# Sequences 4 and 5 of a transformer block sorted by expert each alone instead of as a pair

**Trace summary.** How to read it: one execution, slowest core, us unless ns; L and a number is a source line. 1 busy time by engine, 2 the same in 40 slices (tenths; PEclk the granted TensorE clock), 3 DMA queues, 4 the chain that set the end, 5 groups by cost and what they waited for, 6 DMA issues and landing times.

```text
span 861.6 us, 14443 instructions
## 1 busy us (share of the span) xinstructions
PE 635.8 (74%) x4715; PEld 441.9 (51%) x4715; DVE 482.0 (56%) x1294; ACT 331.2 (38%) x770; POOL 333.4 (39%) x531
## 2 busy tenths in 40 slices
PE   3087669579597959597979788696879887878660
PEld 1032324444363648455856566465647675667560
DVE  6368447457373738274746667475537762265342
ACT  0002327255232625354435445353336545522230
POOL 8003216125147512142275633241645642545304
PEclk9557789799797979899979899898989999888985
DMA  1572232230226362625154643443265655643761
GB/s 55 97 193 56 35 49 58 33 47 21 58 69 144 97 130 76 115 66 139 51 131 132 155 121 107 84 140 65 80 162 158 183 146 159 174 123 109 209 166 49
DMA packets 76969, 91.38 MB, mean 106 GB/s; under 512 B 9696, under 2 KB 60256, under 8 KB 75360
## 3 DMA queue, kind: packets, MB, share of 16 engines
q1 hardware_dynamic: 72800, 82.06, 38.8%
q0 software_dynamic: 4096, 8.40, 3.6%
HBM read 67.95 MB, written 22.09 MB: 104 GB/s over the span
## 4 chain that ended last, share of the span: by engine, by line
PE 35%; DMA 21%; DVE 14%; issue 13%; POOL 10%; SPq 4%; ACT 2%; POOLq 0%; DVEq 0%; ACTq 0%
DMA stack<-parts_scratch 15%; PE ps L802 7%; PE ps L675 4%; PE ps L708 4%; PE ps L814 4%; PE ps L648 4%; POOL rows_in L474 4%; DMA parts_scratch<-parts 4%; PE ps L694 3%; PE ps L671 3%; POOL yg L484 3%; DVE negmax L881 2%; SPq L354 2%; PE ps L734 1%; DVE gate L1005 1%
## 5 line engine op out<-in xcount | busy, mean ns | idle before, releaser
L881 DVE TENSOR_REDUCE negmax<-ps 128x1 f32<-128x384 f32 (+3 forms) x352 | 215.4, 638 | 179.9 <-PE ps L675 171.3
L462 POOL TENSOR_SCALAR_AFFINE_SELECT probs<-probs 128x256 f32<-128x256 f32 (+1 forms) x320 | 115.6, 365 | 330.1 <-ACT probs L526 327.7
L526 ACT ACTIVATE probs<-ps 128x512 f32<-128x512 f32 x320 | 186.4, 597 | 131.2 <-PE ps L694 126.2
L671 PE MATMUL ps<-mask_bf,ident_bf 128*128 128x128 bf16 (+2 forms) x352 | 95.4, 271 | 116.1 <-DMA stack<-parts_scratch 77.7
L675 PE MATMUL ps<-stack 96*128 96x512 bf16 (+3 forms) x512 | 141.8, 336 | 0.0
L694 PE MATMUL ps<-stack 99*128 99x384 bf16 (+3 forms) x512 | 127.6, 314 | 1.6 <-ACT probs L526 1.2
L671 PEld LDWEIGHTS ps<-mask_bf,ident_bf 128*128 128x128 bf16 x352 | 36.1, 102 | 173.3 <-DMA stack<-parts_scratch 80.5
L802 PE MATMUL ps<-xgT,w_tile 128*128 128x128 f32 x792 | 115.1, 292 | 9.6 <-issue 5.8
L802 PEld LDWEIGHTS ps<-xgT,w_tile 128*128 128x128 f32 x792 | 107.1, 206 | 14.9 <-issue 8.5
L1005 DVE SCALAR_TENSOR_TENSOR gate<-th,ps 128x256 f32<-128x256 f32 x131 | 54.4, 415 | 87.5 <-ACT th L583 68.7
L583 ACT ACTIVATE th<-ps 128x256 f32<-128x256 f32 x131 | 50.2, 383 | 130.1 <-PE ps L802 106.6
(11 more groups left out here) (114 smaller groups left out, 745.2 us busy)
## 6 DMA issues: line engine op xcount, KB each, us to landing
w_tile<-in_experts SPq DMA_DIRECT2D x99, 384.0 KB
stack<-parts_scratch SPq DMA_DIRECT2D x96, 128.0 KB
rows_out<-y_routed SPq DMA_DIRECT2D x99, 64.0 KB
parts_scratch<-parts SPq DMA_DIRECT2D x8, 768.0 KB, 4.5
xg<-rows_in SPq DMA_DIRECT2D x21, 256.0 KB
rows_in<-zeros SPq DMA_DIRECT2D x2, 1472.0 KB, 26.0
x_t<-in_x SPq DMA_DIRECT2D x8, 256.0 KB
x_r<-in_x SPq DMA_DIRECT2D x8, 256.0 KB, 6.6
```

The lines of the kernel that those rows point to most:

```text
L462: pool.affine_select(out=area, in_=area, compare_op=ALU.is_ge, fill=0.0, base=0, pattern=pattern, channel_multiplier=-1).then_inc(masked, 1)
L526: act.activation(probs[:, (s * NB + v) % PRING, :], ps[:, SC + v % 2, :], ACT.Exp, scale=SCALE).then_inc(exp_done, 1)
L671: pe.matmul(diagonal, ident_bf[:, :], mask_bf[:, :].rearrange("p (o s) -> p o s", o=1).broadcast_to([P, n, P]), start=True, stop=False, sk ...
L881: dve.tensor_reduce(negmax[:, h0:h0 + n, i], unit[:, :, 0:(i + 1) * P], AX_X, ALU.max, negate=True).then_inc(m_free, 1)
```

**Starting point.**

| | before |
|---|---|
| time, median of 3 runs | 862.11 us (856.9 to 864.63) |
| profiled execution, its time | 863.43 us |
| its span | 861.6 us |
| PE busy | 635.8 us (74%), 4715 matmuls |
| DVE busy | 482.0 us (56%) |
| ACT busy | 331.2 us (38%) |
| POOL busy | 333.4 us (39%) |
| DMA | 91.38 MB, mean 106 GB/s |
| routed steps | 99 |

**Reference program.**

```python
x = _layernorm(x + attn(x, Wq, Wk, Wv, Wo))            # x: (8, 512, 128)
sg = jnp.einsum('td,sdh->tsh', xf, sw1)
su = jnp.einsum('td,sdh->tsh', xf, sw3)
shared_out = jnp.einsum('tsh,shd->td', silu(sg) * su, sw2)
logits = xf @ router_w.T + experts_bias
rw, sel = jax.lax.top_k(logits, 2)
cw = (one_hot(sel, 8) * softmax(rw)[..., None]).sum(axis=1)
g = jnp.einsum('td,edh->teh', xf, w1)                  # H = 256
u = jnp.einsum('td,edh->teh', xf, w3)
moe_out = jnp.einsum('te,teh,ehd->td', cw, silu(g) * u, w2)
x = _layernorm(x + moe_out + shared_out)
```

**Patch.** Sequences 4 and 5 are groups of their own. The tables that the program derives from SORTED follow: the number of groups goes from 5 to 6, the number of routed steps from 99 to 106 (23 + 23 + 15 + 15 + 15 + 15). The begins of the groups, in slots, go from 108, 188, 268, 308, 348 to 108, 188, 228, 268, 308, 348; so the 23 steps of sequences 2 and 3 are put on 40 slots instead of 80, 15 steps of sequence 4 stand on slots 228 to 268, and 15 of sequence 5 on slots 268 to 308, where the 23 of the pair were.

```diff
-SORTED = [[0, 1], [2, 3], [4, 5], [6], [7]]
+SORTED = [[0, 1], [2, 3], [4], [5], [6], [7]]
```

**Forecast.** TensorE was taken to set the pace, fully in some stretches. Added steps at 16 us, less 13 us for steps that leave, gave plus 3 us: 865 us, with 8 in 10 between 853 and 877.

**Outcome.** Run time went up by 3.3%.

The changed kernel takes 892.19 us (median; 888.13 to 895.59), 1.0331 times the kernel before (95% interval 1.029 to 1.0372). It is slower by 3.3%, some 29 us. The ratio and the 29 us rest on fast executions alone, which put the kernel before at some 863.6 us on this comparison, so they differ a little from the medians' own difference. The profiled executions differ by 31.1 us (892.7 against 861.6 us of span).

What follows compares the result with a forecast made beforehand.

Steps and rivals of the forecast that it cites:

- the added steps fill idle time of TensorE: Stretches from the projection of sequence 3 to that of 5: 13.5 added steps at 1.2 us each cost 16 us.
- The low price: Slots of sequences 4 and 5 before: 6.6 more steps cost only 1.9 us, 0.3 us each, filling idle time.
- 13 us back: Stretches from the projection of sequence 5 to that of 7: 6.5 steps leave where TensorE was full, at 2.0 us.
- The strongest slower case: Steps of sequences 2 and 3 fill TensorE as the pair's did; every added step 2.0 us: plus 14, 876 us.
- the 23 steps on half the slots: Steps of sequences 2 and 3, in the strongest way to a slower kernel: they fill TensorE as the pair's did.
- DMA was at half load: DMA queues: the extra weight loads find DMA at half load; no cost was added for them.
- The part behind the last output projection: Tail behind sequence 6: it keeps its steps; no change in time was added for it.
- The counts of moved steps: From projection 3 to 5, some 6.6 and 6.9 steps more; in the two stretches up to 7, 3.1 and 3.4 fewer.

**Why the prediction was wrong.**

The main cause of the 3.3% is the steps that the change puts where each costs more than TensorE needs for it, foremost between the output projections of sequences 4 and 5. (A stretch runs from one sequence's output projection to the next one's.) There 16 steps (routed and shared) became 23, and the stretch grew from 89.0 to 110.5 us, 21.5 of the 31.1 us between the profiled executions. With 8 of the steps in that stretch left out and all else of the change kept, the stretch took 94.4 us, 2.0 us less for each step, and the kernel 872.19 us, ratio 1.0104 instead of 1.0331, which is 2.4 us a step (1.5 to 3.4, an estimate from the intervals); TensorE's own busy time for a step was 1.7 us of it (13.4 us for 8). With all 23 steps kept and the gathers of sequences 2, 3 and 4, with the sums and norms behind them, put later, the stretch took 109.1 us, so the added steps make up most of its growth even without the moved gathers.

Point by point:

- The prediction said that the added steps fill idle time of TensorE and cost 1.2 us each, 16 us for 13.5 of them. This is the step that failed, and the larger miss. The two stretches that gained 13 steps grew by 29.9 us, 2.3 us each. TensorE was busy 20.6 us longer in them, and its idle time did not shrink but went from 34.1 to 43.5 us. From 4 to 5 TensorE's wait for the load of the stacked query and key parts fell (14.7 to 8.3 us), but not by the steps: with 8 of them left out it was 2.7 us, and with all of them and the gathers put back late 16.5 us. Waits for VectorE (4.0 and 2.5 us) and for the x load (3.1 us) were new.
- The low price was drawn from two neighbouring stretches of the kernel before, where 6.6 more steps were said to cost 1.9 us. The trace has 16 and 21 steps there, 5 more, and the stretches differed in other work and waits too: the first had 14.7 us of waiting for the stacked parts and the second none, and GpSimd was busy 25.7 and 47.3 us. So the difference was no price of a step.
- The prediction took 13 us back for the 6.5 steps that leave the stretches from 5 to 7, at TensorE's full 2.0 us. This failed as well. Six steps left, TensorE's busy time fell by 9.4 us, and the stretches shortened by 5.1 us. With 7 more steps left out just there the time fell by about 0.8%, 7 us, which is not clear of the noise. What sets the pace there instead is not shown. A possible reading of the two traces: before, the 16 scatters of the pair ran from 609.7 us on, and the stack loads issued at 622.2 to 623.7 us landed meanwhile, with no wait of TensorE; after, only 8 scatters are left there, and TensorE waits 9.9 us for the stack loads issued at 660.6 to 663.6 us. That the one had hidden the other was not tried.
- The strongest slower case had the right direction and was too small. It priced the added steps at 2.0 us (876 us), but still with the 13 us back. It also expected the 23 steps on half the slots to be costly as such. With sequences 4 and 5 still sorted as a pair, that move alone gave 1.0144, and 1.0004 once the gathers and sums had their old slots: the 6 steps it puts between the projections of sequences 3 and 4 cost 6.3 us there, and later stretches got shorter.
- That DMA was at half load was right. Its share was 0.53 and 0.54 in the two stretches that grew. The part behind the last output projection was nearly right, too (99.8 to 102.5 us). The counts of moved steps were close (13 and 6 in the trace, for 13.5 and 6.5).

Two rivals fell as the main cause. One was that weight loads wait for a down matmul in SyncE's in-order queue and hold up the loads behind them. A fifth weight buffer gained 1.6% with the change and 1.2% without, and with five buffers in both the change still cost 2.9%. That buffer moved SyncE's waits to the stores of routed rows, so the in-order queue as a whole was not tested. The place of the gathers is not it by itself either: with the gathers of sequences 2 and 3 moved 40 slots later and those of 4 moved 27 in the changed kernel, the ratio was 1.0445.

Open: some 1% remains with 8 steps left out (1.0104). From 4 to 5 that kernel takes 94.4 us with 15 steps. The kernel that keeps sequences 4 and 5 as a pair, with the steps of 2 and 3 as close as after the change, takes 94.3 us there with as many steps, and 85.9 us once its gathers stand late. So what remains in this stretch goes with the moved gathers (8.4 us) and not with the second sort. The 6 more steps between the projections of sequences 3 and 4 add some 6 to 8 us in their stretch (94.7 to 100.9 and 103.1). Why the costs do not add up is not shown: the gathers cost 8.4 us beside 15 steps but 1.4 us beside 23 (109.1 against 110.5), and the stretch from 6 to 7, which they moved to in the changed kernel, grew by 9.0 us.

The Trainium skill, page "PSUM — Partial Sum Buffer", section "Engine vs sequencer instructions", says that the queues of ScalarE, VectorE and GpSimd are strict FIFO and that matmuls keep program order. For GpSimd the traces agree: with gathers of 0.95 us among them, the two operations with which it splits a sequence's queries and keys into parts started 6.85 us apart, without them 4.54 us.

The Trainium skill, page "DMA: Bandwidth & Descriptors", section "SWDGE vs HWDGE vs iDMA", says that for DMAs from GpSimd a core of it computes the descriptors in software. No run here shows the descriptors. The trace of the changed kernel does show that such a DMA costs the engine time: 64 gathers kept it busy 61.8 us, 0.97 us each.

**What to carry to other kernels.**

Price an added piece of work where it will stand, on every in-order engine that it enters, and not from the difference of two stretches that also differ in other things. When steps are moved along a common order, ask what follows the last of them (gathers, sums, a norm) and what it will now stand beside, for it moves too. Removing work from a stretch need not give its price back: here TensorE was busy 9.4 us less in two stretches, and they shortened by 5.1 us.

**What had not been expected.**

A fifth buffer for expert weights, with the loads at the same slots, made the kernel before faster: ratio 0.9882 (0.9835 to 0.9928), 855.01 us, although no wait of TensorE for a weight load is listed there. SyncE's waits for down matmuls fell from 213.0 to 25.5 us, and its waits for rows to store rose from 47.6 to 198.4 us; why the kernel gained is not shown. The same buffer takes the changed kernel from 1.0331 to 1.017.

TensorE's granted clock was lower in the stretches that grew than in the dense stretches of the kernel before: 0.91 and 0.90 against 0.93 and 0.96 from 5 to 7. The same two stretches had 0.88 and 0.92 before, so the clock does not explain their growth. In a 20 us stretch with 7.0 us of waiting for the stacked parts (564.6 to 571.5 us) it was 0.66:

```profile
560.00:580.00 20.00, 12.36 (x44) 7.53 (x45) 4.67 (x8) 2.85 (x7) 0.99 (x3) 0.66 0.65 127
```

The transposes of x at 560.7 us, right behind a wait of 3.1 us for their load, took 421 ns each (median); the same ones before, with no wait ahead, took 272 ns. The granted clock was 1.00 from 540 to 557 us, before the waits, and 0.52 from 571.5 to 578 us, right behind the longer one. Behind these waits the matmuls ran at the lower of the clock's two levels, 1.2 GHz instead of 2.4, so here a wait cost more than its own length.
